# Graph kernel, second layer: table row numbers computed four groups at a time

## The chip, the cores and the metric

One Trainium2 chip, one core of it. The metric is the device time of one execution in microseconds (us), as the median of several runs; lower is better. A core has five engines that run side by side and wait for each other through semaphores: TensorE (PE, whose weight loads are the row PEld), VectorE (DVE), ScalarE (ACT), GpSimd (POOL) and SyncE (SP), which here issues most of the transfers. Sixteen DMA engines move the data.

## What is computed

6250 nodes with 128 values each, 100000 edges with their destinations sorted. Two graph layers, each followed by an addition and a layer norm:

```python
x = _layernorm(x + _L0_gnn_ref(x, edge_index, W1, b1, W2, b2, W3, b3), axis=-1)
x = _layernorm(x + _L1_gnn_ref(x, edge_index, edge_weight, W, b), axis=-1)
# _L1_gnn_ref: the layer that the change touches
dst = edge_index[0]; src = edge_index[1]
msgs = edge_values[:, None] * X[src]
AX = jax.ops.segment_sum(msgs, dst, num_segments=X.shape[0])
return jnp.einsum('nd,od->no', AX, W) + b
```

The first layer passes every edge through two dense layers and takes a maximum by destination. The second, above, is a weighted sum of source rows by destination, followed by one product with W (the kernel multiplies x by W first and gathers afterwards).

## The kernel before

The edges lie in T = 784 tiles of 128, and a group is GT = 4 tiles, so that there are G = 196 groups. The first layer fills the first 1100 us. Between the layers the node rows are normed, put in place and multiplied by W: `xw` is written to the table `xw_tab` in DRAM.

The second layer begins with a loop over the 196 groups (`step1` on DVE, ACT and PE, at lines 1296, 830 and 1655; POOL's and SP's loops at lines 481 and 628). I call it the loop of the groups; it is the stretch around the change. Each engine runs a loop body of RING = 12 groups, written out by hand, 16 times over (the first pass and the last four groups stand outside). For group r:

- SP loads the rows of x·W that the group's edges can name into `win` (`chunks`, line 601, two transfers a group, issued at line 607). SP works in pairs of groups: it waits until PE has finished the pair before last (line 630), so a pair's windows are asked for two groups before they are needed. For every second pair, the one whose first group is a multiple of four, it first loads eight row offsets from `base_row` into registers (line 603). Behind the windows it asks for the row numbers of a later pair (`rows1`, line 541).
- DVE compares the row numbers with the partition number and gets the selection matrices `pick` (line 1278, twice a group). It also makes `later` (line 1285): for each of the group's GK = 2 chunks a 114 x 128 matrix of ones and zeros, which tells for each row of the table which blocks of nodes have begun before it.
- PE takes `rows_at`: two products of `later` (114 x 128, bf16) with one column of `step_b` each, into two columns of the bank `s_ps` (line 1640). They are the numbers of the table rows to which the group's results go. Then `fat_rows`: 24 products of 128x128 by 128x128 in fp32 (line 1651), the gathering of the rows proper, into one of three banks in turn (`z_ps`, `t_ps`, `m_ps`).
- ACT evicts the two columns as integers into `row_at`, adding the partition number (line 817), and scales and evicts the six blocks of the big products into `fat` (line 826).
- POOL scatters `fat` to the table `tab` with indirect DMAs, two a group, with `row_at` as the offsets (line 488). It stays a pair behind: it waits until PE has finished the pair after.

Behind the loop the table's rows are loaded again and summed by block of nodes (lines 1336 to 1349 and 1677), and the second norm ends the kernel.

`old(i, r, n)` tells whether a group r of loop pass i exists already (no wait is needed for buffers that were never used), `grp` is the number of the group, `ds` a slice at a number from a register. Engine queues keep the order in which the code is written, and each `wait_ge` holds up all that stands behind it on its engine. `later` lies in the buffer `junk` with UN = 4 slots.

Of the kernel before, what the change touches and what calls it, by code (L numbers as in the profile page):

```python
# [19 lines left out]
UN = 4  # L20
IT = G // UN
RING = 3 * UN
RB = 6
AHEAD = 4
LATE = 2
EARLY = 3
HOT_DVE = 16
FARS = 3
HOT_ACT = 49 - HOT_DVE
# [16 lines left out]
FR = P  # L46
K = T // CK
GK = GT // CK
# [27 lines left out]
WIDE = LO + NX  # L76
# [6 lines left out]
ACT = mybir.ActivationFunctionType  # L83
# [4 lines left out]
BF = mybir.dt.bfloat16  # L88


def gnn_kernel(nc, x, src, dst, edge_weight, W1, b1, W2, b2, W3, b3, WL, bL, out):
    ds = bass.ds
    IOA = bass.IndirectOffsetOnAxis
    with ExitStack() as ctx:
# [31 lines left out]
        iota_p = sb("iota_p", [P, 1])  # L126
# [11 lines left out]
        step_b = sb("step_b", [WIDE, K], BF)  # L138
# [11 lines left out]
        bias = sb("bias", [P, 3])  # L150
# [48 lines left out]
        start = sb("start", [P, H + 1])  # L199
# [17 lines left out]
        junk = sb("junk", [P, GT, P])  # L217
# [19 lines left out]
        run_e = sb("run_e", [P, UN, GT, D])  # L237
# [3 lines left out]
        pick = l1(HX * D, UN * CK * GK * SLOTS).rearrange("p (s j e) -> p s j e", s=UN, j=CK)  # L241
        fat = l1(0, RR * RW).rearrange("p (r w) -> p r w", w=RW)
        node_hot = l1(HX * D, PS * SL * P).rearrange("p (r q n) -> p r q n", q=SL, n=P)
        later = junk[0:WIDE, :, :].rearrange("p t d -> p (t d)").bitcast(BF)[:, 0:UN * GK * FR].rearrange("p (s c j) -> p s c j", s=UN, c=GK)
        row_at = sb("row_at", [P, K], I32)

        free0 = 2 * HX * D
# [32 lines left out]
        s_ps = psum("s_ps", [P, 2, GE])  # L280
# [11 lines left out]
        begin_bank, passed_bank, end_bank = s_ps[0:NX, 1, 0:1], t_ps[:, 0, 0:NPAIR], t_ps[0:1, 0, NPAIR:NPAIR + NX]  # L292
        fat_bank = [z_ps, t_ps, m1_ps]
        sum_bank = [a[:, k, 0:D] for a in (m1_ps, z_ps, t_ps) for k in range(2)][:PS]
        VALS = MANY + GK
        VG = GK * SL * NV
        vals_of = lambda s: s_ps[:, s, VALS:VALS + SB // 2 * VG]
# [49 lines left out]
        pick_done, later_done, keys_done = map(sem, ("pick_done", "later_done", "keys_done"))  # L347
        at_ps, at_ev, fat_ps, fat_ev = map(sem, ("at_ps", "at_ev", "fat_ps", "fat_ev"))
# [6 lines left out]
        def grp(i, r, n=UN):  # L355
            return n * i + r
# [5 lines left out]
        def runs(i, r, n=UN):  # L362
            return not isinstance(i, int) or 0 <= n * i + r < G

        def old(i, r, n=UN):

            return not isinstance(i, int) or n * i + r >= 0
# [29 lines left out]
        def _(pool):  # L397
# [40 lines left out]
            for c in range(CH):  # L438
                k = c % len(edge_rows)
# [13 lines left out]
            for g in range(G):  # L453
                if g >= STOCK:
                    pool.wait_ge(m1_done, g - STOCK + 1)
                for j in range(min(GT, TF - GT * g)):
                    t = GT * g + j
# [23 lines left out]
            for u in range(G // 2):  # L481
                if u + 1 < G // 2:
                    pool.wait_ge(fat_ps, 2 * GK * (u + 2))
                pool.wait_ge(at_ev, 2 * u + 2)
                pool.wait_ge(keys_done, 2 * u + 2)
                for k in range(2 * GK * u, 2 * GK * (u + 1)):
                    pool.wait_ge(fat_ev, k + 1)
                    pool.indirect_dma_start(tab[:, :], IOA(ap=row_at[0:FR, k:k + 1], axis=0), fat[0:FR, k % RR, :], None).then_inc(fat_st[k // GK % RS], 16)  # L488

            for c, cols in enumerate(norm_cols):  # L490
                pool.wait_ge(rstd_done, NC + c + 1)
                for k in by_pool(cols):
                    last = nc.gpsimd.tensor_scalar(acc[:, k, :], acc[:, k, :], rstd[:, k:k + 1], shift_by[:, k:k + 1], ALU.mult, ALU.add)  # L493
# [171 lines left out]
        def _(act):  # L665
# [147 lines left out]
                nc.scalar.activation(xw[:, b * GT:(b + 1) * GT, :], by_block(place_ps[b % len(place_ps)]), ACT.Copy).then_inc(xw_even, 1)  # L813

            def row_at_ev(i, r):
                act.wait_ge(at_ps, grp(i, r, RING) + 1)
                nc.scalar.activation(row_at[0:FR, ds(GK * grp(i, r, RING), GK)], s_ps[0:FR, r % 2, 0:GK], ACT.Identity, bias=iota_p[0:FR, :]).then_inc(at_ev, 1)

            def fat_copy(i, r):
                for c in range(GK):  # L820
# [7 lines left out]
                    last.then_inc(fat_ev, 1)  # L828

            def step1(i, r):  # L830
                row_at_ev(i, r)
                fat_copy(i, r)

            act.wait_ge(fat_zero, 1)
# [42 lines left out]
        def _(dve):  # L877
# [401 lines left out]
                last.then_inc(pick_done, 1)  # L1279

            def later_blocks(i, r):
                s = r % UN
                if old(i, r - UN, RING):
                    dve.wait_ge(at_ps, grp(i, r - UN, RING) + 1)
                V.tensor_tensor(later[:, s, :, :], iota_f[0:WIDE, 0:FR].unsqueeze(1).to_broadcast([WIDE, GK, FR]),
                                firsts[:, ds(GK * grp(i, r, RING), GK)].unsqueeze(2).to_broadcast([WIDE, GK, FR]), ALU.is_ge).then_inc(later_done, 1)

# [6 lines left out]
                              ).then_inc(keys_done, 1)  # L1294

            def step1(i, r):
                if runs(i, r, RING):
                    later_blocks(i, r)
                    picks(i, r)
                if runs(i, r - LATE, RING):  # L1300
                    keys(i, r - LATE)
# [13 lines left out]
            for b in range(1, HX // GT, 2):  # L1315
                dve.wait_ge(xw_ps, b + 1)
                V.tensor_copy(xw[:, b * GT:(b + 1) * GT, :], by_block(place_ps[b % len(place_ps)])).then_inc(xw_odd, 1)
            dve.wait_ge(xw_ps, HX // GT)
            V.memset(fat[:, :, SL * KW:], 0.0).then_inc(fat_zero, 1)
            for r in range(LATE):  # L1320
# [59 lines left out]
        def _(pe):  # L1380
            mm = nc.tensor.matmul
# [235 lines left out]
            for b in range(NB):  # L1617
                c = chunk_of[batch(b)[-1]]
# [13 lines left out]


            def rows_at(i, r):
                s = r % 2
                pe.wait_ge(later_done, grp(i, r, RING) + 1)
                if old(i, r - 2, RING):
                    pe.wait_ge(at_ev, grp(i, r - 2, RING) + 1)
                for c in range(GK):
                    last = mm(s_ps[0:FR, s, c:c + 1], lhsT=later[:, r % UN, c, :], rhs=step_b[:, ds(GK * grp(i, r, RING) + c, 1)], start=True, stop=True)  # L1640
                last.then_inc(at_ps, 1)

            def fat_rows(i, r):
# [9 lines left out]
                    last.then_inc(fat_ps, 1)  # L1653

            def step1(i, r):
                rows_at(i, r)
                fat_rows(i, r)

            pe.wait_ge(step_done, 1)
# [50 lines left out]
```

## Time and profile before

| | us |
|---|---|
| median of three runs (2109.84 to 2115.48) | 2114.04 |
| the profiled execution, whole | 2110.01 |
| its span, first to last instruction | 2108.3 |
| loop of the groups in it, from 1211.7 to 1782.9 | 571.2 |

| engine | busy us | share of the span |
|---|---|---|
| PE | 1774.6 | 84% |
| DVE | 1527.9 | 72% |
| POOL | 1306.3 | 62% |
| ACT | 1036.4 | 49% |

The profile tells for one execution what each engine did and when. A row of the timeline gives the start and the length of a run of like instructions, and in brackets the idle time of the engine just before it with what ended it (idle times under 0.15 us are not named there). Matmuls overlap, so the pace of a run is read from the start of one to the start of the next, not from the lengths. "L1651" is line 1651 of the kernel, and names such as `whole` or `junk` are the program's buffers; `pick` and `fat` are parts of `whole`.

### The profile page before, as it was taken

The numbers are of one execution on the slowest core, as the hardware profiler recorded it, in microseconds if no ns is written. First come the engines' busy times: TensorE is split into PE (matmuls) and PEld (weight loads), VectorE is DVE, ScalarE is ACT, GpSimd is POOL, SyncE is SP. The second block draws the span as 40 slices with busy tenths as digits, with TensorE's granted clock in tenths as the row PEclk, the third lists the DMA queues.
The fourth block names the chain that finished last, engine by engine and source line by source line (L and its number), as shares of the span: only waits on it lengthen the run. The fifth ranks groups of instructions, "written<-read, shape, count | busy, mean of one in ns | idle before, by whom it ended". The sixth has DMA issues, their size and how long they took to land. (4 is left out here: it accounts for less than half of the span.)

```text
span 2108.3 us, 59366 instructions
## 1 busy us (share of the span) xinstructions
PE 1774.6 (84%) x15384; PEld 1587.8 (75%) x15384; DVE 1527.9 (72%) x4331; ACT 1036.4 (49%) x3062; POOL 1306.3 (62%) x1322
## 2 busy tenths in 40 slices
PE   7579888878888788788884599999999998899995
PEld 6567666666666666666662599999999998899995
DVE  6589887888888878878778655555555554788887
ACT  4334333333333333333335466666666665566665
POOL 6777777777777777777765356777776777000001
PEclk9699999999999999999995699999999999999997
DMA  6377766666666666666653678888887887899996
GB/s 187 99 199 207 191 189 181 178 186 182 181 184 185 180 178 185 178 174 180 177 158 118 219 233 264 266 270 273 262 266 260 271 264 240 273 287 287 288 287 190
DMA packets 533188, 452.07 MB, mean 214 GB/s; under 512 B 59003, under 2 KB 498263, under 8 KB 533088
## 3 DMA queue, kind: packets, MB, share of 16 engines
q1 hardware_dynamic: 374544, 260.16, 42.9%
q0 software_dynamic: 53248, 138.03, 21.2%
q10 hardware_dynamic: 105296, 52.84, 8.4%
q14 instruction: 73, 0.60, 0.1%
q8 instruction: 27, 0.44, 0.1%
HBM read 291.44 MB, written 159.37 MB: 214 GB/s over the span
## 5 line engine op out<-in xcount | busy, mean ns | idle before, releaser
L462 POOL DMA_INDIRECT whole<-q_tab,src_ti x782 | 782.9, 1001 | 239.9 <-issue 235.7
L488 POOL DMA_INDIRECT tab<-whole,row_at x392 | 407.4, 1039 | 202.3 <-issue 64.8
L1552 PE MATMUL m_ps<-ident,whole 128*128 128x128 f32 x1568 | 323.8, 289 | 168.0 <-DMA whole<-q_tab,src_ti 149.6
L1278 DVE TENSOR_SCALAR whole<-row_bc,node_id 128x768 f32<-128x768 uint8 x392 | 229.5, 627 | 262.4 <-DMA row_bc<-rel_tab 247.5
L1552 PEld LDWEIGHTS m_ps<-ident,whole 128*128 128x128 f32 x1568 | 241.4, 194 | 206.1 <-DMA whole<-q_tab,src_ti 114.8
L726 ACT ACTIVATE m<-m_ps,bias 128x512 f32<-128x512 f32 x196 | 134.7, 687 | 424.1 <-PE m_ps L1553 424.1
L1553 PE MATMUL m_ps<-oh,win 128*128 128x128 f32 x1568 | 308.6, 279 | 0.0
L1126 DVE TENSOR_TENSOR_SCAN run<-row_bc,run,z_ps 128x512 f32<-128x512 uint8 x195 | 248.1, 1272 | 0.1
L1553 PEld LDWEIGHTS m_ps<-oh,win 128*128 128x128 f32 x1568 | 243.1, 196 | 0.0
L1341 DVE TENSOR_TENSOR whole<-iota_f,whole 128x256 f32<-128x256 f32 (+1 forms) x409 | 184.9, 452 | 59.0 <-PE z_ps L1677 29.8
L731 ACT ACTIVATE z_ps<-z_ps,bias 128x512 f32<-128x512 f32 x196 | 129.8, 662 | 197.2 <-PE z_ps L1565 196.8
L1565 PE MATMUL z_ps<-m,w 128*128 128x512 f32 x392 | 213.3, 626 | 0.0
L1651 PE MATMUL z_ps<-win,whole 128*128 128x128 f32 x1584 | 193.1, 278 | 3.9 <-DMA win<-xw_tab 2.2
L493 POOL TENSOR_SCALAR whole<-whole,rstd,shift_by 128x128 f32<-128x128 f32 x24 | 10.4, 448 | 297.5 <-DVE shift_by L1209 297.5
L1651 PE MATMUL m_ps<-win,whole 128*128 128x128 f32 x1560 | 190.4, 279 | 4.6 <-DMA win<-xw_tab 4.2
L1651 PE MATMUL t_ps<-win,whole 128*128 128x128 f32 x1560 | 190.2, 278 | 4.7 <-issue 3.6
L1651 PEld LDWEIGHTS z_ps<-win,whole 128*128 128x128 f32 x1584 | 181.8, 192 | 4.9 <-issue 2.8
L1574 PEld LDWEIGHTS t_ps<-ident,run 128*128 128x128 f32 x784 | 97.3, 141 | 114.9 <-issue 74.3
L1651 PEld LDWEIGHTS m_ps<-win,whole 128*128 128x128 f32 x1560 | 179.1, 192 | 5.9 <-DMA win<-xw_tab 2.8
L1651 PEld LDWEIGHTS t_ps<-win,whole 128*128 128x128 f32 x1560 | 179.1, 192 | 5.3 <-issue 3.7
L849 ACT ACTIVATE oh<-iota_f,whole 128x128 f32<-128x128 f32 x307 | 123.1, 401 | 115.4 <-DMA whole<-tab 87.0
L1053 DVE TENSOR_TENSOR scratch<-s_ps,blk_oh 128x196 f32<-128x196 f32 x196 | 69.0, 352 | 128.7 <-PE s_ps L1538 128.3
(301 smaller groups left out, 3523.0 us busy)
## 6 DMA issues: line engine op xcount, KB each, us to landing
whole<-tab SPq DMA_DIRECT2D x409, 194.0 KB
win<-p_tab SPq DMA_DIRECT2D x784, 64.0 KB
seg_tab<-run_e ACTq DMA_DIRECT2D x196, 256.0 KB
win<-xw_tab SPq DMA_DIRECT2D x392, 128.0 KB
row_bc<-seg_row_tab SPq DMA_DIRECT2D x196, 128.0 KB
row_bc<-rel_tab SPq DMA_DIRECT2D x196, 96.0 KB
tab<-zeros SPq DMA_DIRECT2D x67, 200.0 KB
whole<-q_tab,src_ti POOLq DMA_INDIRECT x782
```

Source lines behind the costliest of these rows:

```text
L462: pool.indirect_dma_start(qg[:, g % RING, j, :], None, q_tab[:, :], IOA(ap=src_ti[:, t:t + 1], axis=0)).then_inc(q_ld[g % RING], 16)
L488: pool.indirect_dma_start(tab[:, :], IOA(ap=row_at[0:FR, k:k + 1], axis=0), fat[0:FR, k % RR, :], None).then_inc(fat_st[k // GK % RS], 16)
L726: nc.scalar.activation(m1[:, s, :], m1_ps[:, s, :], ACT.Relu, bias=bias12[:]).then_inc(relu1, 1)
L731: nc.scalar.activation(z_ps[:, s, :], z_ps[:, s, :], ACT.Relu, bias=bias[:, 2:3]).then_inc(relu2, 1)
L849: nc.scalar.activation(far[:, r % PS, :], iota_f[:], ACT.Abs, bias=loaded[:, r % PL, key:key + 1], scale=-1.0).then_inc(far_done, 1)
L1126: V.tensor_tensor_scan(run[:, s, :], row_bc[:, r % RB, GE:2 * GE], z_ps[:, s, :], first, ALU.mult, ALU.max).then_inc(run_done, 1)
L1278: last = V.tensor_scalar(pick[:, s, j, :], row_bc[:, s, 0:GK * SLOTS], node_id[:, j:j + 1], None, ALU.is_equal)
L1341: V.tensor_tensor(node_hot[:, r % PS, 0:n, :], iota_f[:, :].unsqueeze(1).to_broadcast([P, n, P]), loaded[:, r % PL, 0:n * KW].rearrange("p ...
L1552: mm(m1_ps[:, s, c], lhsT=qg[:, r % RING, j, :], rhs=ident[:], start=True, stop=False)
L1553: last = mm(m1_ps[:, s, c], lhsT=win[:, r % UN, j, :], rhs=oh[:, s, c], start=False, stop=True)
L1565: mm(z_ps[:, s, :], lhsT=w3[:], rhs=m1[:, s, :], start=True, stop=True).then_inc(z_done, 1)
L1651: last = mm(fat_bank[r % 3][0:FR, c, q * P:(q + 1) * P], lhsT=pick[:, r % UN, j, (c * SL + q) * FR:(c * SL + q + 1) * FR], rhs=win[:, r % ...
```

## The change

The row numbers of four groups (AT = 4) are computed at once. On PE every fourth group starts with eight products in a row instead of each with two; they go to one of three places of eight columns in `s_ps`. On ACT one eviction of eight columns takes the place of four of two. On DVE the comparisons run four groups ahead of the selections, `later` has 12 slots instead of four and lies in `run_e` instead of `junk`, and four of the comparisons are made among the copies of x·W before the loop. POOL's and the other waits follow.

```diff
+AT = 4
+ATS = RING // AT
@@ buffers
-        later = junk[0:WIDE, :, :].rearrange("p t d -> p (t d)").bitcast(BF)[:, 0:UN * GK * FR].rearrange("p (s c j) -> p s c j", s=UN, c=GK)
+        later = run_e[0:WIDE, :, :, :].rearrange("p a t d -> p (a t d)").bitcast(BF)[:, 0:RING * GK * FR].rearrange("p (s c j) -> p s c j", s=RING, c=GK)
...
+        at_bank = [s_ps[0:FR, k % 2, k // 2 * AT * GK:(k // 2 + 1) * AT * GK] for k in range(ATS)]
@@ POOL
-                pool.wait_ge(at_ev, 2 * u + 2)
+                pool.wait_ge(at_ev, 2 * u // AT + 1)
@@ ACT
             def row_at_ev(i, r):
-                act.wait_ge(at_ps, grp(i, r, RING) + 1)
-                nc.scalar.activation(row_at[0:FR, ds(GK * grp(i, r, RING), GK)], s_ps[0:FR, r % 2, 0:GK], ACT.Identity, bias=iota_p[0:FR, :]).then_inc(at_ev, 1)
+                act.wait_ge(at_ps, ATS * i + r // AT + 1)
+                nc.scalar.activation(row_at[0:FR, ds(GK * grp(i, r, RING), AT * GK)], at_bank[r // AT], ACT.Identity, bias=iota_p[0:FR, :]).then_inc(at_ev, 1)
...
             def step1(i, r):
-                row_at_ev(i, r)
+                if r % AT == 0:
+                    row_at_ev(i, r)
                 fat_copy(i, r)
@@ DVE
             def later_blocks(i, r):
-                s = r % UN
-                if old(i, r - UN, RING):
-                    dve.wait_ge(at_ps, grp(i, r - UN, RING) + 1)
+                s = r % RING
+                if old(i, r - RING, RING):
+                    dve.wait_ge(at_ps, ATS * i + r // AT - ATS + 1)
...
             def step1(i, r):
+                if runs(i, r + AT, RING):
+                    later_blocks(i, r + AT)
                 if runs(i, r, RING):
-                    later_blocks(i, r)
                     picks(i, r)
...
                 V.tensor_copy(xw[:, b * GT:(b + 1) * GT, :], by_block(place_ps[b % len(place_ps)])).then_inc(xw_odd, 1)
+                if b // 2 < AT:
+                    later_blocks(0, UN + b // 2)
@@ PE
             def rows_at(i, r):
-                s = r % 2
-                pe.wait_ge(later_done, grp(i, r, RING) + 1)
-                if old(i, r - 2, RING):
-                    pe.wait_ge(at_ev, grp(i, r - 2, RING) + 1)
-                for c in range(GK):
-                    last = mm(s_ps[0:FR, s, c:c + 1], lhsT=later[:, r % UN, c, :], rhs=step_b[:, ds(GK * grp(i, r, RING) + c, 1)], start=True, stop=True)
+                pe.wait_ge(later_done, grp(i, r, RING) + AT)
+                if old(i, r - RING, RING):
+                    pe.wait_ge(at_ev, ATS * i + r // AT - ATS + 1)
+                for g in range(AT):
+                    for c in range(GK):
+                        k = GK * g + c
+                        last = mm(at_bank[r // AT][:, k:k + 1], lhsT=later[:, r + g, c, :], rhs=step_b[:, ds(GK * grp(i, r + g, RING) + c, 1)], start=True, stop=True)
                 last.then_inc(at_ps, 1)
...
             def step1(i, r):
-                rows_at(i, r)
+                if r % AT == 0:
+                    rows_at(i, r)
                 fat_rows(i, r)
```

## Rows read from the trace of the kernel before

**Rows 1.** Busy time by stage: the loop of the groups, and what follows it.
```profile
core 0: us, PE busy (x) PEld busy (x) DVE busy (x) ACT busy (x) POOL busy (x), PEclk, DMA share, GB/s
1235.00:1782.90 547.90, 537.96 (x4916) 532.80 (x4915) 292.18 (x752) 362.43 (x1323) 392.89 (x379) 1.00 0.83 265
```
**Rows 2.** Timeline of PE inside the loop: start, length, what.
```profile
1409.57 2.92 PE L1651 MATMUL t_ps<-win,whole 128*128 128x128 f32 x24
1412.33 0.19 PE L1640 MATMUL s_ps<-step_b,junk 114*128 x2
1412.38 2.92 PE L1651 MATMUL m_ps<-win,whole 128*128 128x128 f32 x24
1415.14 0.19 PE L1640 MATMUL s_ps<-step_b,junk 114*128 x2
...
1420.78 0.19 PE L1640 MATMUL s_ps<-step_b,junk 114*128 x2
```
**Rows 3.** Timeline of PE before the loop: products of the same form in runs of 16.
```profile
1204.56 1.95 PE L1630 MATMUL z_ps<-wT,whole 128*128 128x128 f32 x16
1206.35 1.95 PE L1630 MATMUL m_ps<-wT,whole 128*128 128x128 f32 x16
1208.13 1.95 PE L1630 MATMUL z_ps<-wT,whole 128*128 128x128 f32 x16
```
**Rows 4.** The line of the small products: durations in ns min/median/max, first and last start.
```profile
L1640 PE MATMUL s_ps<-step_b,junk x392: 163/165/170, 1211.7 to 1779.9; 114*128 x180, 114*128 114x1 bf16 x16
L1640 PEldq FUSED_REGOPS  x360: 46/46/51, 1247.5 to 1766.2; - x180
```
**Rows 5.** Timeline of PE in the first layer: four one-column products, then a wide one.
```profile
600.54 0.27 PE L1530 MATMUL s_ps<-ones_b,blk_oh 128*49 128x1 bf16 x4
600.73 0.26 PE L1531 MATMUL s_ps<-blk_oh,after_b 128*128 128x196 bf16 x1
```
**Rows 6.** What PE waited for at line 1651 in the loop: us, times.
```profile
  DMA win<-xw_tab: 7.3, 16
  issue: 1.8, 4
```
**Rows 7.** Chain of waits through one late window: start, length, what.
```profile
1276.89 1.80 PE z_ps L1651 x16
1278.69 0.02 issue
1278.71 0.02 SPq L631
1278.72 0.04 issue
1278.77 2.08 SPq L603
...
1281.57 0.03 issue
1281.60 3.77 DMA win<-xw_tab
1285.37 0.13 issue
1285.50 2.94 PE z_ps L1651 x24
```
**Rows 8.** Timeline of PE: the first of its twenty waits in the loop, and the last.
```profile
1249.58 2.94 PE L1651 MATMUL z_ps<-win,whole 128*128 128x128 f32 x24 [0.24 <-DMA win<-xw_tab]
...
1771.50 2.92 PE L1651 MATMUL z_ps<-win,whole 128*128 128x128 f32 x24 [0.58 <-issue]
```
**Rows 9.** The offset loads of SP: durations in ns min/median/max.
```profile
L603 SPq TENSOR_LOAD <-base_row x49: 1658/1957/2466, 1205.9 to 1765.3; - x49
```
**Rows 10.** The comparisons on DVE and the evictions on ACT: durations in ns.
```profile
L1285 DVE TENSOR_TENSOR junk<-iota_f,whole x196: 407/414/427, 1197.2 to 1775.6; 114x256 bf16<-114x256 f32 x196
L817 ACT ACTIVATE row_at<-s_ps,iota_p x196: 262/271/294, 1212.0 to 1780.9; 128x2 f32 x180, 128x2 int32<-128x2 f32 x16
```
**Rows 11.** Timeline of DVE and PE: a copy of x·W, and the first group whose window is late.
```profile
1204.76 0.69 DVE L1317 COPY whole<-m_ps 128x512 f32<-128x512 f32 x1 [1.10 <-PE m_ps L1630]
...
1226.67 2.92 PE L1651 MATMUL t_ps<-win,whole 128*128 128x128 f32 x24 [3.15 <-issue]
```
**Rows 12.** Waits in the loop, longest first in total: us, times, longest.
```profile
DVE whole L1278 <- DMA row_bc<-rel_tab: 241.1, 86, 6.5
ACT whole L826 <- PE m_ps L1651: 63.2, 122, 1.6
ACT whole L826 <- DMA tab<-whole,row_at: 3.9, 5, 1.3
```
**Rows 13.** Timeline of POOL and PE at the end of the loop.
```profile
1778.79 1.91 POOL L488 DMA_INDIRECT tab<-whole,row_at  x1 [0.30 <-issue]
1779.94 2.92 PE L1651 MATMUL z_ps<-win,whole 128*128 128x128 f32 x24
1783.61 0.97 POOL L488 DMA_INDIRECT tab<-whole,row_at  x1 [0.30 <-issue]
1792.53 0.97 POOL L488 DMA_INDIRECT tab<-whole,row_at  x1 [0.30 <-issue]
```

## The prediction

> **What bounds the kernel now.** I read the busy time by stage first, then PE's timeline in the loop of the groups, then the waits and the chain. The change touches that loop alone, so it can only move its 571 us. In it PE is busy 537.96 of 547.90 us at the full granted clock of 1.00; POOL has 392.89, ACT 362.43, DVE 292.18 [rows 1]. PE is the bound, and the reader is to see that a share of 98% leaves about 10 us of idle time.
>
> PE's timeline gives the beat: from one pair of small products to the next, 1412.33 to 1415.14, and over three groups 1412.33 to 1420.78, which is 2.817 us a group [rows 2]. The 24 big products alone would need less. Before the loop the same form runs in blocks of 16 with nothing between them, and these start at 1204.56, 1206.35 and 1208.13: 3.57 us for 32, or 0.1116 us each, though every block there begins behind a wait and in another bank [rows 3]. So 24 take 2.678 us, and the two small products with the way to them and back cost 2.817 - 2.678 = 0.139 us a group. Their own share is small: the two rows' 0.19 us less one duration of 0.165 puts the second 0.025 to 0.03 us behind the first [rows 2, 4], and the first big one starts again 0.05 us after the first small one (1412.38 after 1412.33). The other 0.08 us lies behind it, inside the next run of 24: from 1412.38 to 1415.14 is 2.76, not 2.678. I read it as the cost of going from a short bf16 product back to fp32 products whose weights nothing long enough has hidden. It is paid once for each change, not once for each product.
>
> PE also waits. The stretch holds 378 small products, so 189 groups, which at 2.817 make 532.4 us; 547.9 - 532.4 = 15.5 us are waits. Twenty of them are long enough to be named, 9.1 us together, nearly all for the window transfer [rows 6, 8]; the other 6.4 us are shorter ones. The chain through a late window shows how they arise: PE ends a pair at 1278.69, SP loads offsets for 2.08 us, issues the two transfers of the next window (the second at 1281.60), which lands 3.77 us later, and PE starts at 1285.50 [rows 7]. That is 6.8 us against some 5.7 us that PE has work for. The offset load varies from 1.66 to 2.47 us and comes at 49 of the 98 pairs [rows 9]; the first and the last named wait [rows 8] lie before groups 12 and 192, the first of a loop pass and of the last four, both of that kind. The windows are therefore a second bound that is just about level with PE.
>
> **The change part by part.**
>
> Small products on PE. Removed: four changes a turn of four groups, at 0.139, that is 0.556 us. Added: one change with eight products, 0.139 + 6 x 0.03 = 0.319 us. Saved 0.237 us a turn, and 49 turns make 11.6 us. What is not shown is eight such products in a row. Four in a row take (600.73 - 600.54) / 4 = 0.047 us each to the start of the next product, on the way into a wider one [rows 5]; this is the dear bound, and then eight cost 0.139 + 6 x 0.047 = 0.421 and a turn saves 0.135, in all 6.6 us. The cheap bound is 0.025 each: 0.289 and 13.1 us. I take 0.03, from the row that has the very same product.
>
> The Trainium skill speaks against this ("TensorE: Matmul & The Clock Gate", Back-to-back issue gap): a matmul never follows another sooner than about 25 ns, but where the sequencer decodes in microcode each takes about 62 ns. By 25 the sum would be the cheap bound. By 62, an estimate from that page, eight would cost 0.08 + 8 x 0.062 = 0.576 us, more than the 0.556 removed, and the change would be worth nothing. The rows here, 0.03 and 0.047, speak for the lower figure, but only two and four in a row were seen.
>
> Lateness of windows. A window is late or not by the time from the end of a pair to the start of the group two later. PE's work in that time before the window of a fourth group was 2 x 2.678 + 2 x 0.139 + 0.055 = 5.69 us; after, 2 x 2.678 + 0.24 for the eight that stand ahead of its wait = 5.60. SP's offsets and the transfer do not get shorter. So in a turn whose window is late these 0.09 us are not gained, only the 0.139 or so that falls in the other half. With 20 named waits, most of them taken to be of this kind, and some of the short ones I count half of the 49 turns, 25 x 0.09 = 2.3 us lost. The other pairs have no offset load, and their time stays as it was: the eight products stand in it.
>
> Crowding. The transfers get 2% less time at a DMA share of 0.83 [rows 1]. The nearest row has no price for that; it is bounded by nothing on one side and, on the other, by 0.1 us more on each of 49 window landings, 4.9 us. A transfer of 3.77 us [rows 7] that gets longer by the 1.2% that the whole traffic gets denser by loses 0.05 us; I take 0.05 in the 25 late turns, 1.3 us.
>
> Comparisons on DVE. The same 196 of 0.414 us [rows 10]; none is added. Four of them move ahead, among the copies of x·W, where DVE idles 1.10 us before each copy [rows 11], so nothing; if that cover were gone it would be 1.7 us. The others move four groups ahead and stand in front of the picks of their step. Their new wait is for the eight products two turns back. DVE is never more than four groups ahead of PE, since a pick needs the products of the fourth group before, so that wait is always met already. Behind it are picks, keys and the bias additions. DVE idles 241.1 us for its row numbers in the loop [rows 12]. PE's wait for the comparisons of group r+3 is for work that DVE now does before the picks of group r, for which PE waits anyway. Nothing.
>
> Evictions on ACT. 147 of 196 go, 0.271 us each [rows 10]: 39.8 us of ACT, which waits for PE [rows 12] before each block. Nothing of it is on the path; the one that stays may be some ns longer. Its bank place is reused a whole pass later, so PE's wait for it is met. POOL waits for fewer evictions and earlier ones; its true wait is for the big products. SP and its transfers aren't touched, nor is anything moved past them.
>
> Ends. Group 4 starts at 1226.67 after 3.15 us of waiting [rows 11] for a window that is asked for when all of x·W is stored, a time that does not move; what the first four groups save (0.2 us) is lost. At the other end POOL's last eight scatters follow PE's last product; the eighth last starts at 1783.61, 0.75 us after PE is done (1779.94 + 2.92), held by a slow one of 1.91 [rows 13]. Then POOL, not PE, sets the end: up to 0.75 us lost. I take 0.6 for both.
>
> Sum: 11.6 - 2.3 - 1.3 - 0.6 = 7.4 us; I round down to 7.0, since a short wait between the named ones is undercounted more easily than over. Against the profiled execution, 2110.0 - 7.0 = 2103.0. That execution lies 4.0 under the median of the runs shown, so for the median I give 2114.0 - 7.0 = 2107.0 us.
>
> **The rivals.**
>
> The windows take over. If landings get later by 0.1 us or more, as they do if the transfers rather than SP and the offsets set the beat, 4.9 us go instead of 1.3, and more turns become late: 2 to 4 us saved, 2111. For it speaks that the margin is level now and the DMA share 0.83 with a landing of 3.77 us; against it that 2.08 of the 6.8 us in the chain are offset load [rows 7], which does not crowd.
>
> Nothing is late any more than now and all is gained: the time is then 2114.0 - 11.6 = 2102.4. For it speaks that 29 turns have no named wait; against it the 6.4 us of short waits, which show that many are just met.
>
> The eight go at the pace of their register operations. Each small product has one of 46 ns on PE's sequencer [rows 4], and one turn now has eight in a row. At 0.046 a turn costs 0.08 + 8 x 0.046 = 0.448 and saves 0.108, in all 5.3 us, of which the 4.2 of lateness, crowding and ends go: 2113. The page named above would make it 2115 by its 62 ns, an estimate.
>
> The eight are not fed in time (slower). If the sequencer gave as long again to the product itself, 0.092 us each, a turn would cost 0.08 + 0.736 = 0.816 instead of 0.556, and 49 x 0.26 = 12.7 us come on top: 2127. It decides from (0.556 - 0.08) / 8 = 0.06 us a product. Against both: the first register operation starts at 1247.5 [rows 4], and the group to which it belongs runs its big products at 1249.58 behind a wait of 0.24 [rows 8], so the sequencer is about 1.7 us, some 15 big products, ahead, and eight can be made ready under them.
>
> POOL. POOL's scatter and its pause take (392.89 / 379 + 0.30) x 4 = 5.35 us a pair [rows 1, 13] and a pair of PE comes down from 5.63 to 5.51. It stays below, and ACT waited for scatters only 3.9 us in all [rows 12]. This would cost 1 or 2 us at most and lies in the range of the forecast.
>
> **How the numbers follow.** Forecast (5 to 9 us saved) 0.45; all gained (over 9) 0.15; windows take over (1 to 5 saved) 0.30; register pace 0.05; not fed in time 0.05. A measurement can tell about 0.3%, here 6.3 us, from no change. Of the forecast's cases a good two thirds lie beyond that, and all of "all gained": faster 0.47. The rest of the forecast, the windows and the register pace make 0.47, slower 0.06 with a little for windows that crowd more than thought. The range goes from the cheap bound less little, 2102, to the dear bound with the windows late, 2114.0 - 6.6 + 2.3 + 1.3 + 0.6 = 2111.6, and a little on for the scatter of the runs, 2113.
>
> **What would show it.** PE's timeline: three groups in four without a row of small products between them, starts 2.68 us apart; every fourth with eight in a row of some 0.24 us before the next big one. If the eight take over 0.45, the feed was slow. The twenty waits for windows should be about as many and sum to some 2 to 4 us more; if they sum to 8 more, the windows took over. The loop should end 7 us sooner at the same clock. ACT should have 49 evictions at line 817's place. The prediction is wrong if big products after each other across groups don't keep 0.1116 us, or if the window's landing rises by more than 0.1.

## The result, and the profile after

| | us |
|---|---|
| before, median of 11 runs | 2111.92 |
| changed, median of 11 runs (2098.37 to 2109.47) | 2103.47 |
| ratio, with its 95% interval | 0.9963 (0.9952 to 0.9974) |
| the profiled execution, whole and span | 2103.64, 2101.9 |

The interval is 5.5 to 10.1 us faster, the middle 7.8. Three quantities carry the rest of this text. First, the products: PE's timeline between two runs of eight, in a turn of four groups without any wait. Columns are the start, the length and what.

```profile
1292.32 0.34 PE L1648 MATMUL s_ps<-step_b,run_e 114*128 x8
1292.52 2.92 PE L1659 MATMUL t_ps<-win,whole 128*128 128x128 f32 x24
1295.28 2.84 PE L1659 MATMUL m_ps<-win,whole 128*128 128x128 f32 x24
1297.96 2.84 PE L1659 MATMUL z_ps<-win,whole 128*128 128x128 f32 x24
1300.64 2.84 PE L1659 MATMUL t_ps<-win,whole 128*128 128x128 f32 x24
1303.32 0.34 PE L1648 MATMUL s_ps<-step_b,run_e 114*128 x8
```

A turn takes 1303.32 - 1292.32 = 11.00 us, where four groups took 4 x 2.817 = 11.27 [rows 2]. Groups without small products start 2.68 us apart, so the big ones keep their 0.1116 us across groups and banks. The eight take 0.20 us to the next product, 0.025 each, and the run behind them 2.76 instead of 2.68: one loss of 0.08, as read ahead of the change for two products, and paid once.

Second, the waits of PE. This is what ended its idle time before line 1659 in the loop of the changed kernel (us, times):

```profile
  DMA win<-xw_tab: 12.0, 25
  ACT whole L829: 3.0, 3
  DVE whole L1282: 0.9, 2
  issue: 0.4, 2
```

That is 16.3 us in 32 named waits against 9.1 in 20 before [rows 6]. The names ACT and DVE mislead here. At the three waits put down to ACT (groups 49, 60 and 72) the bank that PE needs had been free for 5.4 to 6.3 us and the selections had been done for 3.4 us or more; at the two put down to DVE the selections had been done for 1.7 us or more. What is left to wait for in the code of line 1659 is the window. Third, the busy time of the stage; columns as in [rows 1]:

```profile
1232.00:1776.20 544.20, 527.38 (x4907) 522.13 (x4905) 291.70 (x749) 340.59 (x1181) 391.50 (x378) 1.00 0.82 267
```

PE stands idle 16.8 of 544.2 us, where it was 9.9 of 547.9 [rows 1]. The clock is the same. ACT works 21.8 us less and nobody gains by it. From the first to the last big product the loop takes 567.0 us in this execution (1208.93 to 1775.88) and took 570.8. Only 3.8 us of the 6.4 by which the two spans differ are therefore made in the loop; 2.3 were there already when the products with W began (1194.75, 1197.09 before), in code that the change does not touch. One pair of executions is not the measurement, and each trace differs from the next by some us. So I count on the medians for the net gain and on the traces for its terms.

### The profile page after: what moved, and what is told of

It is laid out like the page before. It is cut to its first block and busy times, and to the rows that moved or that the text cites. A ratio compares the mean times of both kernels' runs of the same rounds, so it can differ in the third digit from the quotient of the medians.

```text
span 2101.9 us, 58681 instructions
## 1 busy us (share of the span) xinstructions
PE 1763.3 (84%) x15384; PEld 1577.2 (75%) x15384; DVE 1528.0 (73%) x4331; ACT 1014.4 (48%) x2915; POOL 1303.7 (62%) x1322
```

## The experiments

Each ratio is to runs of the kernel before on the same chip. "Waits" below is my sum over the starts in PE's timeline from the sixth group on: each step from the last big product of a group to the first of the next, against the shortest of its kind. It includes what is too short to be named, but not what a run of 24 loses inside itself. "Loop" goes from the first to the last start of a big product. Both are of one profiled execution each.

| kernel | ratio to before (95%) | loop us | waits us |
|---|---|---|---|
| before | 1 | 570.8 | 15.0 |
| changed | 0.9963 (0.9952 to 0.9974) | 567.0 | 23.1 |
| changed, again | 0.9972 (0.996 to 0.9985) | 568.7 | 22.8 |
| one group at a time | 1.0001 (0.999 to 1.0013) | 574.0 | 18.2 |
| before, offsets early | 0.9918 (0.99 to 0.9937) | 554.4 | 0.4 |
| changed, offsets early | 0.9868 (0.9847 to 0.9889) | 543.5 | 1.2 |
| two groups, offsets early | 0.9887 (0.9867 to 0.9907) | 547.7 | 1.4 |
| changed, eight one group later | 1.0004 (0.9992 to 1.0015) | 569.5 | 22.8 |

**The changed kernel again.**

> The changed kernel again, with a second profile. Theory (PE's small products cost 12.4 us less, and waits for windows take 4 to 8 us of it back): 0.995 to 0.998 of before; in the loop of the groups the waits of PE sum to 20 to 25 us where before had 15, and the part of the loop that is products falls by 12.4 us. Rival (the profiled execution was an unlucky one, and nothing is taken back on average): waits of 14 to 17 us and a loop about 12 us shorter.

Measured: 0.9972. The waits are 22.8 us, as in the first profile of the changed kernel; the rival's unlucky execution is out. Two runs below turned out to be repeats of the two kernels, and with them there are three profiles of each form:

| form | loop | named waits | all waits | lost inside runs |
|---|---|---|---|---|
| two products in every group (before, one group at a time, before with the load written twice) | 570.8, 574.0, 572.3 | 9.1, 12.2, 12.0 | 15.0, 18.2, 17.5 | 0.6, 0.5, 0.6 |
| eight in every fourth (changed, again, changed with the load written twice) | 567.0, 568.7, 567.1 | 16.3, 15.6, 15.9 | 23.1, 22.8, 23.4 | 1.9, 4.2, 1.9 |

The last column is a second loss, which comes with the waits. A run of 24 is 2.568 us from its first to its last start when its window is on time and no small products lie ahead. Behind a late window it is 2.665, and its second product starts 0.208 us after the first instead of 0.112. A run behind small products is 2.649 anyway, and 2.665 when its window is late. So a late window costs a run 0.10 us more in the changed kernel, in three groups of four, and next to nothing in the kernel before. In "changed, again" one wait also took the clock down for the run behind it, which needed 4.38 us instead of 2.77 (granted clock 0.66 from 1242.90 to 1246.30, 1.00 before and from 1247.4 on):

```profile
1243.29 4.54 PE L1659 MATMUL t_ps<-win,whole 128*128 128x128 f32 x24 [2.19 <-issue]
1247.67 2.84 PE L1659 MATMUL m_ps<-win,whole 128*128 128x128 f32 x24
```

The waits grow by 6.2 us on the mean and the loss inside the runs by 2.1. The products give 12.6 (below), and PE's wait before the fifth group is 0.2 shorter. That leaves 4.5 us, and the loops are 4.8 apart on the mean. The medians show more: 0.9963, 0.9972 and 0.9969, or 7 us. With three executions of each form, whose loops differ by up to 3.2 us among themselves, that is no contradiction, but the traces do not account for the last 2 us.

**The comparisons ahead and the buffer alone.** Two things are edited: AT, and PE's wait, since the places for the row numbers now alternate between the two banks of `s_ps` from group to group:

```diff
-AT = 4
+AT = 1
-                if old(i, r - RING, RING):
-                    pe.wait_ge(at_ev, ATS * i + r // AT - ATS + 1)
+                if old(i, r - 2, RING):
+                    pe.wait_ge(at_ev, grp(i, r - 2, RING) + 1)
```

> The change with AT = 1: the comparisons one group ahead, in the other buffer with 12 slots, but two products and one eviction in every group as before. Theory: all of the gain is the batching, so 0.999 to 1.001 of before. Rival (the gain comes from DVE's running ahead or from the other buffer): 0.996.

Measured: 1.0001. The other buffer and comparisons one group ahead are worth nothing, for or against. Comparisons four groups ahead without the batching were not run; that they too are worth nothing follows only from the account of PE's time.

**The offset load off the chain.** In both kernels SP loads the eight offsets before it waits for PE:

```diff
                 if u + 2 < G // 2:
+                    offsets(2 * u + UN)
                     sp.wait_ge(fat_ps, 2 * GK * (u + 1))
```

> The kernel before, with SP's load of eight offsets moved ahead of the wait for PE, so that 1.66 to 2.47 us leave the chain of every second window. Theory (late windows are the second bound, through the offset load): PE's waits at every fourth group go, some 9 to 12 us, 0.9945 of before. Rival (the transfers' own crowding sets the windows' landing): they land as late, within 3 us of before. Rival (POOL's scatters are next, 5.35 us a pair): a gain under 6 us, with waits of PE for ACT.

> The changed kernel with the same move. Theory: all 12.4 us of the products come through, 0.988 of before (about 2087 us), that is 0.994 of the kernel before with early offsets. Rival (POOL's scatters become the bound, 5.35 us a pair against PE's 5.5): less than half of that comes through, 0.991 of before or more, and PE waits for ACT, which waits for scatters to land.

Measured: 0.9918 and 0.9868, medians of 2094.25 and 2084.09 us. In the kernel before, the waits go from 15.0 to 0.4 us. The first theory is right and was too modest: 17 us, not 12, because the waits before other groups (5.5 of the 15.0 us) went with those before every fourth. The windows of the other pairs have no offset load in their chain: their second transfer is issued 0.8 us after the end of the pair in both kernels. Why they come in time once the load is moved was not tested. SP's own load even got longer, and it does not matter where it now stands (durations in ns, minimum, median, maximum; 1957 was the median in [rows 9]):

```profile
L603 SPq TENSOR_LOAD <-base_row x49: 1662/2440/3142, 1207.9 to 1749.5; - x49
```

The chain of the same kernel shows what is left: PE after PE.

```profile
1292.60 0.03 PE s_ps L1644 x2
1292.63 2.79 PE z_ps L1655 x24
1295.42 0.03 PE s_ps L1644 x2
1295.45 2.79 PE t_ps L1655 x24
```

With nothing to wait for, the change brings 0.9868 / 0.9918 = 0.995, or 10.2 us between the medians, 11.0 between the two loops. POOL is not the next bound at this pace: over the loop of the changed kernel with early offsets PE is busy 520.79 of 521.20 us beside POOL's 390.85, with DMA at 0.86.

```profile
1232.00:1753.20 521.20, 520.79 (x4911) 519.53 (x4909) 288.75 (x747) 342.11 (x1182) 390.85 (x378) 1.00 0.86 278
```

The traffic is as dense here as in any of the kernels, and windows are still on time. So a share of 0.86 does not by itself make them late, though they are now asked for 1.5 us sooner after the end of the pair and could hide a slower landing. This kernel beats the kernel before by 27 us and the changed one, run beside it, by 22.

**Two groups at a time**, with early offsets, so that the price of the products can be read without waits:

```diff
-AT = 4
+AT = 2
```

> AT = 2 with the offsets loaded early, so that no window is late: four products in a row at every second group. Theory (a change of form costs about 0.10 us before and behind, 0.025 each product): two changes and eight products make 0.40 us a turn, against 0.556 with four changes and 0.30 with one, so 7.6 of the 12.4 us: 2087 us, 0.988 to 0.9895 of before. Rival (a product costs as much as a change): near the kernel with two products a group and early offsets, 0.9918.

Measured: 2086.97 us, 0.9887. The timeline of PE:

```profile
1281.76 0.24 PE L1652 MATMUL s_ps<-step_b,run_e 114*128 x4
1281.87 2.92 PE L1663 MATMUL z_ps<-win,whole 128*128 128x128 f32 x24
1284.63 2.84 PE L1663 MATMUL t_ps<-win,whole 128*128 128x128 f32 x24
1287.31 0.24 PE L1652 MATMUL s_ps<-step_b,run_e 114*128 x4
```

Across all turns the medians are these: two products take 0.055 us from the first of them to the first big one, four take 0.105, eight 0.205, and each of the three is followed by 0.081 lost at the next big one. A turn pays 4 x 0.136 = 0.544, 2 x 0.186 = 0.372 or 0.286 us; against the first, 49 turns save 8.4 and 12.6 us. The loops give 6.7 and 11.0: the waits in them are 1.0 and 0.8 longer than in the kernel with two products a group, and PE's wait before the fifth group another 0.7 in each.

**What the 0.08 us are.** Behind each pair of small products, in the kernel before with early offsets, a third one with the same weights and more columns:

```diff
+                last = mm(s_ps[0:FR, s, P:2 * P], lhsT=later[:, r % UN, 1, :], rhs=ones_b[0:WIDE, :], start=True, stop=True)
                 last.then_inc(at_ps, 1)
```

> The kernel before with early offsets, and a third product behind each two small ones: the same weights, but 128 columns of ones, into unused columns of the bank (its result is not used). It shows what the 0.08 us are that the first big product loses. Theory (the fp32 weights of the next product have nothing long enough to hide behind): the third product hides them, so the first big product keeps its 0.112 us to the next and the three together cost little more than the two, under 0.03 us a group. Rival (a fixed price for going from bf16 to fp32): the 0.08 stay, and a group gets some 0.055 us longer.

> As the kernel with a third product of 128 columns behind the two small ones, but 384 columns. With 128 columns the first big product's distance to the next fell from 0.193 to 0.163 us, not to 0.112. Theory (what is lost there is the load of the fp32 weights, longer than 128 columns can hide): with 384 it falls to 0.112, and each group is 0.13 to 0.16 us longer. Rival (part of it is a fixed price of the change of form): it stays at 0.163.

The third product of 128 columns, and then the one of 384, in PE's timeline of the two kernels (one run each):

```profile
1402.66 0.19 PE L1644 MATMUL s_ps<-step_b,junk 114*128 x2
1402.71 0.22 PE L1645 MATMUL s_ps<-ones_b,junk 114*128 114x128 bf16 x1
1402.77 2.89 PE L1656 MATMUL t_ps<-win,whole 128*128 128x128 f32 x24
1405.50 0.19 PE L1644 MATMUL s_ps<-step_b,junk 114*128 x2
```

```profile
1400.78 0.19 PE L1644 MATMUL s_ps<-step_b,junk 114*128 x2
1400.84 0.32 PE L1645 MATMUL s_ps<-ones_b,junk 114*128 114x384 bf16 x1
1401.00 2.84 PE L1656 MATMUL m_ps<-win,whole 128*128 128x128 f32 x24
1403.67 0.19 PE L1644 MATMUL s_ps<-step_b,junk 114*128 x2
```

The run of 24 goes from 2.76 to 2.73 (1402.77 to 1405.50) and then to 2.67 us, which is its price without a change of form. The step from the first big product to the second falls from a median of 0.193 us to 0.163 and 0.111. So the loss is not a price of the change from bf16 to fp32; a run behind a late window, with no bf16 product near, shows it too (0.208 us, above). It is time that a long enough product hides. The rows of the weight loads (PEld) show which. These are the loads for the run of 24 in the kernel without a third product, with the 128 columns, and with the 384:

```profile
1292.47 2.76 PEld L1655 LDWEIGHTS z_ps<-win,whole 128*128 128x128 f32 x24
1402.71 2.76 PEld L1656 LDWEIGHTS t_ps<-win,whole 128*128 128x128 f32 x24
1400.84 2.81 PEld L1656 LDWEIGHTS m_ps<-win,whole 128*128 128x128 f32 x24
```

The first fp32 load begins 0.023 us ahead of its product without the third one (product at 1292.49), 0.054 with 128 columns (1402.77) and 0.160 with 384 (1401.00). Inside a run each load begins 0.110 us ahead of its product. What is missing to that, 0.087, 0.056 and nothing, is what the run loses: 0.081, 0.051 and nothing. So the 0.08 us are the part of the first fp32 weight load that no product covers. My expectation that the first would hide it all failed (0.051 were left), and so did the size of the second: each group got 0.08 us longer, not 0.13 to 0.16, since I left out what is won back. The loops agree: 559.6 and 568.9 us are 5.1 and 14.5 over the kernel without the third product (0.025 x 196 = 4.9 and 0.077 x 196 = 15.1). The whole times are 2.6 and 12.0 over (2096.84 and 2106.22); these are single runs.

**The place of the eight.** The changed kernel, with the eight and their eviction ahead of the second group of every four:

```diff
-                if r % AT == 0:
-                    rows_at(i, r)
+                if r % AT == 1:
+                    rows_at(i, r - 1)
```

> The changed kernel, its eight products (and their eviction) one group later: ahead of the big products of the second group in every four, for the same four groups. The products cost PE the same. Theory (the second bound is the time from the end of a pair to the window two groups later; the eight cost nothing in a turn whose window is late when they stand inside that time, as in the changed kernel, and their full 0.3 us when they stand outside): I replayed the groups of the profiled execution with each window's time kept; with the eight in their present place 7 to 8 us are saved, one group later 0 to 2. So 0.999 to 1.001 of before, PE's waits summing to 28 to 32 us. Rival (the place does not matter, waits come from crowded transfers): 0.996 to 0.997, as the changed kernel.

Measured: 1.0004. All of the gain is gone, with the same products at the same price. Its timeline of PE shows the reason:

```profile
1284.87 2.94 PE L1659 MATMUL z_ps<-win,whole 128*128 128x128 f32 x24 [1.75 <-DMA win<-xw_tab]
1287.64 0.34 PE L1648 MATMUL s_ps<-step_b,run_e 114*128 x8
1287.85 2.92 PE L1659 MATMUL t_ps<-win,whole 128*128 128x128 f32 x24
```

PE waits 1.75 us for the window of the fourth group, and only then, and one group on, does the eight. In the changed kernel they lie in that time and cost nothing there. The first run shows the second loss as well: 2.77 us to the eight instead of 2.68, and the run behind the eight loses its 0.08 again. In the changed kernel one run pays for both, the late window and the eight ahead of it (2.665 against 2.649). 38 of 47 windows of a fourth group came late here, against 35, 25 and 36 in the three profiles of the changed form. The rival, that the place does not matter, is out. The waits are 22.8 us and not the 28 to 32 that I expected; with the 5.0 us lost inside the runs they are 27.8. The mean of the three changed profiles is 25.8, and the loop of 569.5 is 1.9 above theirs. That execution took 2107.39 us, 5 under its kernel's median of 2112.40, so the trace and the medians don't match in size, and only the medians bear the verdict.

**All windows late.** Two attempts to put more into the chain of every fourth group's window. The first wrote the offset load twice:

```diff
-                if g % 4 == 0:
+                for _ in range(2 if g % 4 == 0 else 0):
```

> The kernel before, its offset load for every second pair made twice, so that about 1.9 us more stand in the chain of every window of a fourth group and all of these are late. Theory and rival alike: 80 to 90 us slower, 1.04 of before. It is the ground for the next one.

> The changed kernel with the same doubled load. Theory (in a turn whose window is late only what lies outside the wait is gained, one change of 0.14 us less what little the eight leave): 5.7 us, half of the 12.4, faster than the kernel before with the doubled load, 0.9973 of it. Rival (the waits are made by crowding, and the change makes it worse): no gain or a loss against it. Rival (the products are gained whatever waits): 12 us.

Measured: 0.9991 (0.9977 to 1.0005) and 0.9969 (0.9953 to 0.9986). The edit came to nothing. The trace still holds 49 loads; the first of each two, whose result nothing used, was probably dropped in compiling. Both are repeats, and serve as such above.

```profile
L603 SPq TENSOR_LOAD <-base_row x49: 1659/1964/2451, 1206.9 to 1768.6; - x49
```

The second put three tiny transfers ahead:

```diff
                 if g % 4 == 0 and g > 0:
+                    for k in range(3):
+                        sp.dma_start(base_tab[0:1, GT * g + k:GT * g + k + 1], base_row[0:1, GT * g + k:GT * g + k + 1]).then_inc(base_ld, 16)
```

> The kernel before, with three transfers of four bytes each (to DRAM that nobody reads) issued ahead of the windows of every fourth group. At 0.58 us of SP's queue each they put 1.7 us into the chain of these windows and no traffic to speak of, so that all of them are late. Replay of the groups: 73 to 78 us slower, 1.035 of before. It is the ground for the next one.

> The changed kernel with the same three transfers. Theory (in a turn whose window is late only what lies outside the wait is gained, one change of form less what little the eight leave there): 5.7 us faster than the kernel before with the three transfers, 0.9974 of it. Rival (the waits come from crowding, and the change makes it worse): nothing gained or a loss against it. Rival (the products are gained whatever waits): 12 us.

Measured: 2175.10 us, 1.0287 (1.0244 to 1.0329), and 2174.38 us, 1.0276 (1.0237 to 1.0315). The ground is as foreseen in kind, but 64 us slower and not 73 to 78. The three transfers take 0.25 us each and not 0.58 (their queue instruction; 0.89 us for the three), and the load behind them 2.26 instead of 1.96, so the chain to the second transfer got 1.2 us longer (2.80 to 4.02), not 1.7. 48 x 1.2 is 58 of the 64 us: what is in that chain reaches the end nearly whole. The other question stays open. Between the two the difference is 0.7 us, but each interval reaches 8 to 9 us to either side, so that none of the theory's 5.7, nothing at all, and the rival's 12 can be excluded. The two profiled executions differ the other way: loops of 638.0 and 641.4 us.

One reason can be read there. Behind the longer waits the granted clock falls from 2.4 to 1.2 GHz: for 17 us in all in the loop of the kernel before with the three transfers, and for 37.5 us in that of the changed one, where no other loop shows it but for "changed, again". PE's timeline of the changed kernel with the three transfers, and its busy time in the stretch (columns as in [rows 1]):

```profile
1467.85 4.57 PE L1663 MATMUL t_ps<-win,whole 128*128 128x128 f32 x24 [2.45 <-DMA win<-xw_tab]
1472.26 2.84 PE L1663 MATMUL m_ps<-win,whole 128*128 128x128 f32 x24
```

```profile
1467.90:1471.30 3.40, 3.40 (x18) 3.40 (x19) 0.66 (x2) 0.79 (x3) 1.95 (x2) 0.56 0.82 240
```

The run takes 4.41 us instead of 2.77. Inside the runs this execution loses 17.3 us and the other 7.2, and the 10 us between them are more than the theory's 5.7. The times of the runs go with their clocks: 2166.4 to 2184.0 us at a mean of 0.958 to 0.950 over the whole execution in the changed kernel, 2166.9 at 0.958 and 2173.7 to 2178.6 at 0.954 in the other. Whether the change itself brings more such falls, one trace each can't tell. I lean on nothing here.

## Why the prediction was right

Forecast 2107.0 us, 7.0 faster than the runs then shown; measured 7.8 faster (5.5 to 10.1), and 5.9 and 6.5 faster (ratios of 0.9972 and 0.9969) in the two repeats.

- **Small products.** Forecast 11.6 us, from the row with two in a row at 0.03. In the trace it is 12.6, because eight go at 0.025, the cheap bound. The dear bound of 0.047, from four products of the first layer, has no bearing. The idea that carried the sum, a loss of 0.08 us a change and a small price a product, held (0.055, 0.105 and 0.205 us ahead, 0.081 behind, for two, four and eight), and so did the reading of the 0.08 as weights that nothing hides.
- **The two slow feeds.** The eight are fed in time, at 0.025 us each. With the floor of about 25 ns of the Trainium skill ("TensorE: Matmul & The Clock Gate", Back-to-back issue gap) this agrees; its 62 ns for each matmul decoded in microcode does not show. The 2115 that the prediction gives for 62 ns leaves out the 4.2 us of lateness, crowding and ends that its own rival of the register pace takes off; with them it would be 2119.
- **Lateness.** Forecast 2.3 us and 1.3 for crowding, 3.6 in all. Measured: the waits grow by 6.2 and the runs lose another 2.1, 8.3 in all. That late windows take back part of the gain was right, and the place was shown twice: the waits vanish with the offset load off the chain, and the eight are free only inside the time for the window. The size was short by 4.7. Part of this is turns that had been just in time and became late: 25, 28 and 24 of 47 windows of a fourth group were late in the three profiles before, 35, 25 and 36 after. These windows took 4.1 of the 6.2 us, the other groups 2.0, where the prediction put nothing. And the prediction had no term for the 0.10 us that a run without small products loses behind a late window. About 1.6 of the 2.1 us on the mean are that loss, 0.5 the one fall of the clock.
- **Crowding.** I find no sign of it. The trace doesn't give the landing of each window, but the time from the end of a pair to PE's start on the late fourth-group window behind it does not grow: 6.01, 5.91 and 5.85 us as medians before, 5.88, 5.75 and 5.91 after. From the second issue of a late window to PE's start lie, as medians, 2.88, 3.20 and 3.19 us in the three profiles with two products a group and 3.14, 3.03 and 3.11 in the three with eight; and the kernel with early offsets, at a DMA share of 0.86, has no late windows to speak of. The term of 1.3 us was the wrong name for part of the lateness.
- **Ends.** Forecast 0.6 lost. The last eight scatters start 0.98 us after the start of the last big product (1776.86 after 1775.88), 1.02 before: nothing lost. At the beginning group 4 starts 14.2 us after the first group, 14.8 before. Of these 0.6 us, 0.27 are the products of the first turn, counted already; 0.3 are gained.
- **DVE and ACT at nothing.** Nothing speaks against it: 1.0001 with the buffer changed and the comparisons one group ahead. The four comparisons between the copies of x·W cost nothing. DVE still idles ahead of every copy, for 0.76 us where it was 1.10 [rows 11], and PE's runs of 16 keep 1.79 us.

```profile
1200.00 0.69 DVE L1322 COPY whole<-z_ps 128x512 f32<-128x512 f32 x1 [0.76 <-PE z_ps L1637]
1200.61 0.41 DVE L1289 TENSOR_TENSOR run_e<-iota_f,whole 114x256 bf16<-114x256 f32 x1
```

- **POOL.** It was put at 1 or 2 us. Nothing of it shows: the only waits of PE that name ACT, 3.0 us in one profile of the changed kernel, are waits for windows (see the result).
- **The signs.** The named waits should have been about as many and 2 to 4 us more. They are 20, 24 and 19 before and 32, 24 and 30 after, 4.8 us more on the mean and 7.2 in the first pair, where 8 would have meant that the windows took over. The loop ended 6.7 us sooner, but 2.9 of these were there at its start.

The forecast for the whole was right and its main mechanism was too, but the agreement is partly luck. Against the sum of 7.4 us, 1.0 more came from the products, 4.7 less from the waits and the runs behind them, and 0.9 more from the ends; that makes 4.6, as the loops of the traces show (4.8), while the medians gave 5.9 to 7.8. In the first pair 2.3 us of the difference lay ahead of the products with W, where the change does nothing. The rival of the windows was the better account of the size of the waits, though not of its cause.

## What to carry to other kernels

Price small products by the weight load that they leave uncovered behind them (here 0.08 us, against 0.025 a product), not by their number, and gather them where PE comes back from them once. Then look at where the saved time lies: if another chain of fixed length runs from one point of the loop to another, work inside that stretch is free while the chain is late, and work outside it is not. Count what a wait costs behind itself as well: the load that it leaves uncovered, and the clock where the wait is long. Take the fixed part of such a chain (here a load of offsets behind a wait that it does not need) off it first; with that done the same change brought 10 us instead of 7, and the step itself 17.

## What the runs showed of the hardware

- The first fp32 product behind one-column bf16 products loses 0.081 us before the next one starts. Its weight load begins 0.023 us ahead of it, inside a run 0.110. A bf16 product of 128 columns between them brings the loss to 0.051 (load 0.054 us ahead), one of 384 columns to nothing (0.160 ahead).
- The first fp32 product behind a late window loses 0.097 us (0.208 to the next product instead of 0.112), and no more than that when small products lie ahead of it too.
- One-column bf16 products in a row start 0.025 us apart, for four and for eight, each with new weights of 128 columns and a register operation of 46 ns of its own.
- SP's load of eight offsets took a median of 1.96 us behind its wait for PE and 2.44 us in front of it.
- Behind waits of PE of 2.45 us (changed kernel with the three transfers) and 2.19 us ("changed, again") the granted clock fell to 1.2 GHz, and a run of 24 fp32 products took 4.41 and 4.38 us instead of 2.77; PE was busy throughout until it was back at 2.4 GHz.
